# Split VectorE operations in branch 0, and batch statistics of the first MLP layer in two parts

## The diff under test

The three VectorE operations that make features and remainders in a step of branch 0, from step 4 to step 16, are each issued as two: the first two tiles, then the rest; the semaphore is raised by the second. The copy of the last quarter of the sums is issued as two halves of the hidden channels. Once the first two quarters of the batch are transposed, VectorE takes the first layer's statistics of that half of the batch; the other half follows when the rest is there, and `bn_aggr` joins the two. In every layer the column of the negated gain is no longer made: the shift is formed as (bias - mean - bias) times the scale, plus beta.

```diff
-        stats = sb("stats", [CH, OC, 6])
+        stats = sb("stats", [CH, OC, 2, 6])
         mean_var = sb("mean_var", [CH, OC, 2])
-        norm = sb("norm", [CH, 5, OC])
+        norm = sb("norm", [CH, 4, OC])
...
             for t in range(BT):
                 act.wait_ge(acc_done, t + 1)
-                act.activation(h0_b[:, t, :], acc[t][:, 0:HIDDEN], ACT.Copy).then_inc(h0_copied, 1)
+                for a, b in ([(0, HIDDEN)] if t < BT - 1 else [(0, HIDDEN // 2), (HIDDEN // 2, HIDDEN)]):
+                    act.activation(h0_b[:, t, a:b], acc[t][:, a:b], ACT.Copy).then_inc(h0_copied, 1)
...
-            def product(br, kind, J, s, T, R, from_chip):
-
-                dst = feat[0:R, s, 0:T, :]
-                if kind == "diag":
-                    a, b = opA[0:R, 0:T, :], opC[0:R, 0:T, :]
-                elif J == 1:
-                    a = proj_t[:, br, 0:1, :].to_broadcast([P, T, BATCH])
-                    b = opB[:, s, 0:T, :]
-                elif J == 2:
-                    dst = dst.rearrange("p (r i) b -> p r i b", i=2)
-                    a = proj_t[:, br, 0:2, :].unsqueeze(1).to_broadcast([P, 2, 2, BATCH])
-                    b = opB[:, s, 0:2, :].unsqueeze(2).to_broadcast([P, 2, 2, BATCH])
-                else:
-                    a = proj_t[:, br, 0:J, :]
-                    b = emb_t[:, J % 2, :].unsqueeze(1) if from_chip else opB[:, s, 0:1, :]
-                    b = b.to_broadcast([P, T, BATCH])
-                dve.tensor_tensor(dst, a, b, ALU.mult).then_inc(feat_ready, 1)
+            def product(br, kind, J, s, T, R, from_chip, parts):
+
+                for a, b in parts:
+                    dst = feat[0:R, s, a:b, :]
+                    if kind == "diag":
+                        first, second = opA[0:R, a:b, :], opC[0:R, a:b, :]
+                    elif J == 1:
+                        first = proj_t[:, br, 0:1, :].to_broadcast([P, b - a, BATCH])
+                        second = opB[:, s, a:b, :]
+                    elif J == 2:
+                        r, rr = a // 2, b // 2
+                        dst = dst.rearrange("p (r i) b -> p r i b", i=2)
+                        first = proj_t[:, br, 0:2, :].unsqueeze(1).to_broadcast([P, rr - r, 2, BATCH])
+                        second = opB[:, s, r:rr, :].unsqueeze(2).to_broadcast([P, rr - r, 2, BATCH])
+                    else:
+                        first = proj_t[:, br, a:b, :]
+                        second = emb_t[:, J % 2, :].unsqueeze(1) if from_chip else opB[:, s, 0:1, :]
+                        second = second.to_broadcast([P, b - a, BATCH])
+                    last = dve.tensor_tensor(dst, first, second, ALU.mult)
+                last.then_inc(feat_ready, 1)
...
+                parts = [(0, 2), (2, T)] if br == 0 and n0 <= GATE_AFTER else [(0, T)]
...
-                    product(br, kind, J, s, T, R, n0 == FROM_CHIP)
+                    product(br, kind, J, s, T, R, n0 == FROM_CHIP, parts)
                     dve.wait_ge(w_hi_ready, n0 + i + 1)
-                    dve.tensor_tensor(w_lo[0:R, s, 0:T, :], w_raw[0:R, s, 0:T, :],
-                                      w_hi[0:R, s, 0:T, :].bitcast(fp32), ALU.subtract).then_inc(w_lo_ready, 1)
+                    for a, b in parts:
+                        last = dve.tensor_tensor(w_lo[0:R, s, a:b, :], w_raw[0:R, s, a:b, :],
+                                                 w_hi[0:R, s, a:b, :].bitcast(fp32), ALU.subtract)
+                    last.then_inc(w_lo_ready, 1)
                     dve.wait_ge(feat_hi_ready, n0 + i + 1)
-                    dve.tensor_tensor(feat_lo[0:R, s, 0:T, :], feat[0:R, s, 0:T, :],
-                                      feat_hi[0:R, s, 0:T, :].bitcast(fp32), ALU.subtract).then_inc(feat_lo_ready, 1)
+                    for a, b in parts:
+                        last = dve.tensor_tensor(feat_lo[0:R, s, a:b, :], feat[0:R, s, a:b, :],
+                                                 feat_hi[0:R, s, a:b, :].bitcast(fp32), ALU.subtract)
+                    last.then_inc(feat_lo_ready, 1)
...
+            def half_statistics(h, c):
+                return dve.bn_stats(stats[:, c, h, :], bank[4 + c][0:CH, h * BATCH // 2:(h + 1) * BATCH // 2])
+
+            dve.wait_ge(half_turned_ready, 1)
+            for c in range(OC):
+                half_statistics(0, c).then_inc(half_counted, 1)
+
             for layer in range(3):
                 src = bank[4:8] if layer % 2 == 0 else bank[0:4]
 
                 def statistics(c):
                     dve.wait_ge(h_ready, OC * layer + c + 1)
-                    link(dve.bn_stats(stats[:, c, :], src[c][0:CH, :]))
-                    if layer >= 1:
+                    if layer == 0:
+                        dve.wait_ge(half_counted, c + 1)
+                        link(half_statistics(1, c))
+                        parts = stats[:, c, :, :].rearrange("p t s -> p (t s)")
+                    else:
+                        link(dve.bn_stats(stats[:, c, 0, :], src[c][0:CH, :]))
                         dve.wait_ge(root_ready, OC * (layer - 1) + c + 1)
-                    dve.bn_aggr(mean_var[:, c, :], stats[:, c, :]).then_inc(var_ready, 1)
+                        parts = stats[:, c, 0, :]
+                    dve.bn_aggr(mean_var[:, c, :], parts).then_inc(var_ready, 1)
 
                 def scale_and_shift(c):
                     col = lambda q: norm[:, q, c:c + 1]
@@ -990,14 +1013,12 @@
                     dve.wait_ge(var_ready, OC * layer + c + 1)
                     if layer >= 1:
                         dve.wait_ge(act_ready, OC * (layer - 1) + c + 1)
-                    dve.tensor_scalar(col(2), mean_var[:, c, 0:1], bias, bias, ALU.add, ALU.subtract).then_inc(dve_chain, 1)
+                    dve.tensor_scalar(col(2), bias, mean_var[:, c, 0:1], bias, ALU.subtract, ALU.subtract).then_inc(dve_chain, 1)
                     chain[0] += 1
                     dve.wait_ge(root_ready, OC * layer + c + 1)
                     link(dve.reciprocal(col(0), col(0)))
-                    dve.tensor_scalar(col(1), col(0), gain, None, ALU.mult).then_inc(dve_chain, 1)
-                    chain[0] += 1
-                    link(dve.tensor_scalar(col(3), col(0), gain, -1.0, ALU.mult, ALU.mult))
-                    dve.tensor_scalar(col(4), col(2), col(3), beta, ALU.mult, ALU.add).then_inc(norm_ready, 1)
+                    link(dve.tensor_scalar(col(1), col(0), gain, None, ALU.mult))
+                    dve.tensor_scalar(col(3), col(2), col(1), beta, ALU.mult, ALU.add).then_inc(norm_ready, 1)
...
             def turn_sums(t):
-                pe.wait_ge(h0_copied, t + 1)
                 for c in range(OC):
+                    if t == BT // 2:
+                        pe.wait_ge(half_counted, c + 1)
+                    if c % 2 == 0:
+                        pe.wait_ge(h0_copied, t + 1 + (c // 2 if t == BT - 1 else 0))
                     last = pe.transpose(bank[4 + c][0:CH, t * P:(t + 1) * P], h0_b[:, t, c * CH:(c + 1) * CH], ident[:, :])
                     if t == BT - 1:
                         last.then_inc(h_ready, 1)
+                if t == BT // 2 - 1:
+                    last.then_inc(half_turned_ready, 1)
```

More of the change, by code:

```diff
@@ L341, in build @@
         h0_copied = sem("h0_copied")
+        half_turned_ready = sem("half_turned_ready")
+        half_counted = sem("half_counted")
         h_ready = sem("h_ready")
@@ L726, in _ @@
                         act.activation(feat_hi[0:CH, layer, c, :], src[c][0:CH, :], ACT.Relu,
-                                       bias=norm[:, 4, c:c + 1], scale=norm[:, 1, c:c + 1]).then_inc(act_hi_ready, 1)
+                                       bias=norm[:, 3, c:c + 1], scale=norm[:, 1, c:c + 1]).then_inc(act_hi_ready, 1)
                         if c + 1 < OC:
@@ L730, in _ @@
                     act.activation(feat[0:CH, layer % 2, c, :], src[c][0:CH, :], ACT.Relu,
-                                   bias=norm[:, 4, c:c + 1], scale=norm[:, 1, c:c + 1]).then_inc(act_ready, 1)
+                                   bias=norm[:, 3, c:c + 1], scale=norm[:, 1, c:c + 1]).then_inc(act_ready, 1)
             act.wait_ge(y_ps_ready, 1)
```

## The computation

```python
xe = emb[x + OFFSETS[None, :]]                       # 512 x 39 x 16
z = jnp.max(xe, axis=2)
a = relu(relu(z @ sen_w1.T + sen_b1) @ sen_w2.T + sen_b2)
x_sen = a[:, :, None] * xe
# bilinear: p = (v @ W.T)[:, I_IDX] * v[:, J_IDX], for the 741 pairs
x_con = concatenate([bilinear(xe, Wb1), bilinear(x_sen, Wb2)], axis=1)
h = x_con                                            # 512 x 23712
for w, b, g, be in layers:                           # 400, 400, 400
    h = relu(g * (h @ w.T + b - mean) * rsqrt(var + 1e-5) + be)
return h @ mw3.T + mb3
```

## Where the time went without the edit

| | before |
|---|---|
| time, median of 3 | 491.99 us |
| profiled execution | 492.27 us, span 490.4 us |
| TensorE matmuls busy | 479.7 us (98%), granted clock 1.00 |
| VectorE busy | 349.8 us (71%) |
| ScalarE busy | 215.8 us (44%) |
| VectorE product or remainder, branch 0 | 2.29 us for 2048 elements a partition, 1.76 us for 1536 |
| GpSimd busy | 125.1 us (26%), of it 84 gathers 115.4 us, mean 1373 ns |
| TensorE idle, 150 to 165 us | 1.76 us |

### Its profile

How to read it: one execution, slowest core, us unless ns; L and a number is a source line. 1 busy time by engine, 2 the same in 40 slices (tenths; PEclk the granted TensorE clock), 3 DMA queues, 4 the chain that set the end, 5 groups by cost and what they waited for, 6 DMA issues and landing times.

```text
span 490.4 us, 6584 instructions
## 1 busy us (share of the span) xinstructions
PE 479.7 (98%) x2612; PEld 453.9 (93%) x2612; DVE 349.8 (71%) x326; ACT 215.8 (44%) x206; POOL 125.1 (26%) x102
## 2 busy tenths in 40 slices
PE   8999999999998999999999999999999999999997
PEld 5999999989998989999899999999999999999762
DVE  6888878657768865964858867768778776671675
ACT  5874535234344434333534335254434424251564
POOL 6778888878860000000000000000000000000230
DMA  8367888445773571429789885433965542400000
GB/s 205 92 202 244 286 206 280 136 142 169 225 216 113 166 256 55 143 78 303 230 297 348 215 233 181 144 84 132 264 187 178 172 160 88 147 31 1 0 2 0
DMA packets 35690, 81.07 MB, mean 165 GB/s; under 512 B 6050, under 2 KB 9644, under 8 KB 35565
## 3 DMA queue, kind: packets, MB, share of 16 engines
q1 hardware_dynamic: 29361, 73.28, 47.6%
q10 hardware_dynamic: 3616, 6.75, 3.8%
q0 software_dynamic: 2688, 0.69, 1.3%
HBM read 70.41 MB, written 6.62 MB: 157 GB/s over the span
## 4 chain that ended last, share of the span: by engine, by line
PE 58%; POOL 23%; issue 6%; DVE 6%; DMA 3%; ACT 3%; ACTq 0%; SPq 0%; DVEq 0%
POOL rows_b L548 23%; PE looked L1110 9%; PE looked L1111 9%; PE looked L1112 9%; PE distance L1112 9%; PE distance L1110 9%; PE distance L1111 9%; DMA opB<-blocks 2%; DVE feat_lo L961 1%; PE looked L1198 1%; DVE stats L982 1%; DMA rows_b<-in_emb,table_row 1%; DVE feat L846 1%; DVE w_lo L958 1%; ACT feat_hi L701 1%
## 5 line engine op out<-in xcount | busy, mean ns | idle before, releaser
L699 ACT ACTIVATE w_hi<-w_raw 128x1600 fp32r<-128x1600 f32 (+2 forms) x48 | 67.0, 1395 | 162.0 <-PE distance L1112 148.8
L958 DVE TENSOR_TENSOR w_lo<-w_raw,w_hi 128x1600 fp32r<-128x1600 f32 (+2 forms) x48 | 78.8, 1642 | 78.5 <-ACT w_hi L699 78.5
L1110 PE MATMUL looked<-w_hi,feat_hi 128*128 128x400 f32 (+1 forms) x364 | 127.3, 350 | 3.4 <-DVE feat_lo L961 3.1
L1111 PE MATMUL looked<-w_lo,feat_hi 128*128 128x400 f32 (+1 forms) x364 | 125.5, 345 | 0.0
L1112 PE MATMUL looked<-w_hi,feat_lo 128*128 128x400 f32 (+1 forms) x364 | 125.3, 344 | 0.0
L1112 PE MATMUL distance<-w_hi,feat_lo 128*128 128x400 f32 (+1 forms) x364 | 125.1, 344 | 0.0
L1110 PE MATMUL distance<-w_hi,feat_hi 128*128 128x400 f32 (+1 forms) x364 | 125.0, 344 | 0.0
L1111 PE MATMUL distance<-w_lo,feat_hi 128*128 128x400 f32 (+1 forms) x364 | 124.5, 342 | 0.0
L548 POOL DMA_INDIRECT rows_b<-in_emb,table_row x84 | 115.4, 1373 | 25.6 <-issue 25.3
L961 DVE TENSOR_TENSOR feat_lo<-feat,feat_hi 128x2048 fp32r<-128x2048 f32 (+2 forms) x48 | 98.8, 2059 | 1.9 <-ACT feat_hi L701 1.9
L556 POOL TENSOR_TENSOR feat_lo<-feat,feat_hi 100x512 fp32r<-100x512 f32 x6 | 7.7, 1291 | 324.5 <-ACT feat L730 324.5
(11 more groups left out here) (149 smaller groups left out, 299.9 us busy)
## 6 DMA issues: line engine op xcount, KB each, us to landing
w_raw<-in_w SPq DMA_DIRECT2D x30, 800.0 KB, 4.6
w_raw<-in_w SPq DMA_DIRECT2D x20, 600.0 KB, 3.8
opB<-blocks SPq DMA_DIRECT2D x29, 256.0 KB, 4.6
opC<-blocks SPq DMA_DIRECT2D x7, 768.0 KB, 6.0
opB<-blocks SPq DMA_DIRECT2D x7, 512.0 KB, 6.1
blocks<-emb_t ACTq DMA_DIRECT2D x6, 512.0 KB, 3.4
opB<-blocks SPq DMA_DIRECT2D x2, 1024.0 KB, 9.1
blocks<-proj_t ACTq DMA_DIRECT2D x7, 256.0 KB, 3.8
```

The lines of the kernel that those rows point to most:

```text
L699: act.activation(w_hi[0:R, s, 0:T, :], w_raw[0:R, s, 0:T, :], ACT.Copy).then_inc(w_hi_ready, 1)
L958: dve.tensor_tensor(w_lo[0:R, s, 0:T, :], w_raw[0:R, s, 0:T, :], w_hi[0:R, s, 0:T, :].bitcast(fp32), ALU.subtract).then_inc(w_lo_ready, 1)
L1110: pe.matmul(out, hi, w_hi[0:R, s, q, :], start=start, stop=False)
L1111: pe.matmul(out, hi, w_lo[0:R, s, q, :], start=False, stop=False)
```

## Timing with the edit

Faster: a run takes 0.53% less time than it did.

The changed kernel took 488.34 us (median of seven runs, 487.88 to 489.25). Seven runs of the kernel before, beside it, had a median of 490.76 us (489.59 to 492.61). By the medians it is 2.4 us faster; the ratio is 0.9947, 95% interval 0.9927 to 0.9967, which is 2.6 us of 490.76, between 1.6 and 3.6 us. The profiled execution took 487.93 us, its span is 486.1 us.

The account below looks back on a forecast made before the run. TensorE, busy 98% of the span, was taken to bound the kernel. From 491.99 us, less 1.9 for two waits, plus 0.2 for the split, less 1.6 for the tail: 488.7 us, 80% between 486.7 and 491.2.

Parts of the forecast that it names:

- The gate: TensorE's longest wait, 1.8 us, while VectorE idles 2.89 us before its maxima for late gathered rows; both waits together: 1.9 us gain.
- the wait of block 3: TensorE's 0.6 us wait before the transposes of block 3; sooner gathers remove most of it, within the 1.9 us gain.
- How far the gathers advance: GpSimd's gathers, let in sooner between halved VectorE operations, were estimated to end 2 to 4 us sooner.
- a half often just misses the gather's next request: Gathers repeat at best every 1.24 us, a half takes 1.2 us, so a gather often waits for the next end.
- The cost of the split: Additional VectorE instructions cost about 0.1 us each; where feat_lo is late some reaches TensorE: 0.2 us back.
- The tail: The small layers at the end, where engines take turns: split statistics and one dropped operation per chunk save 1.6 us.
- first layer: First layer of the tail: gain capped near 1.1 us by the second layer's products, which run without gaps on TensorE.
- second layer: Second layer of the tail: its own gain is swallowed by its products, which run without gaps on TensorE.
- last part: Last layer of the tail: gives 0.5 us.
- the later chunks of the first layer: Tail chunks after the first: gain about 0.22 us, as ScalarE then limits them.
- The rival, gathers that get no earlier opening and slower steps: Back-to-back halves open nothing earlier; TensorE waits 0.3 us more at some ten steps: 493.4 us; chance of slower 0.04.

## Looking back

### Why the prediction was right, and which term was mis-sized

The main cause of the outcome is twofold. The tail became 1.68 us shorter (32.28 to 30.60 us from the copy of the last quarter of the sums to the last activation; 30.61 us in the kernel with the tail alone changed). And TensorE's wait at the gate, which costs 2.0 us where it occurs, was in none of the four profiles of kernels in which the gathers on GpSimd were helped to end sooner. With VectorE's operations in halves alone, and with VectorE's operations whole but eight gathers taken off GpSimd (plain transfers of other rows in their place), the kernels took 489.74 and 489.15 us beside 491.1 us.

The first part is the surer one in the full change. With the tail alone changed the kernel took 488.31 us, no more than the 488.34 us of the full change, so what the halves add to the new tail is not shown by the medians.

- **The gate, forecast at 1.9 us together with the wait of block 3.** The mechanism was right: gathers let in sooner, VectorE's 2.89 us of idle time ahead of the maxima gone, TensorE's wait gone. In the profiled pair the rounding of the weights on ScalarE, which follows the pace of TensorE, came 0.34 us sooner after the change in step 16 (147.77 and 148.11 us) and 2.34 us sooner in step 18 (163.57 and 165.91 us), so the gate gave 2.0 us. The wait of block 3 gave 0.8 us: from that rounding in step 8 to the one in step 10 the kernel before took 18.56 us and the seven others 17.7 us. Together that is more than 1.9 us for this pair, but too much as an average, and this is the term that was mis-sized. The forecast took the two waits from one profile as the kernel's. But in four profiled executions with whole operations and all gathers the gate's wait was there in two, and the block 3 wait in one. With the halves alone the kernel was 1.4 us faster by the medians. The rest of the 2.65 us by which the pair differs ahead of the tail has other origins: the changed kernel was 0.3 us later at step 4, lost 0.2 us to the split, and waited 0.3 us less near 240 us.
- **How far the gathers advance, forecast at 2 to 4 us.** It was about 5 us from the 37th gather on (77.4 us in place of 82.8 us), and in the profiled pair 8.6 us, as the executions already differed by 4.3 us at the 37th, ahead of nearly everything that was split. That a half often just misses the gather's next request was right in steps 9 to 16, which have three tiles: with halves there alone the stretch took 81.97 us, within the 81.65 to 84.16 us of the kernels with whole operations, and four gathers fitted into 6.53 us with and without them. For steps 4 to 8, four of which have four tiles, it was too pessimistic: halves there gave 4.6 us. No profile shows a gain from this surplus: with halves in steps 9 to 16 the last rows landed at 145.43 us and with halves in all thirteen steps at 140.48 us, and from ScalarE's rounding in step 16 to the one in step 18 both took 15.80 us.
- **The cost of the split, forecast at 0.2 us.** Right: from ScalarE's rounding of the weights at 57 us to the one at 92 us the two kernels split there took 34.66 and 34.68 us, and the six others 34.46 or 34.47 us, 0.2 us less. Two halves took 2.35 us where the whole took 2.29, so an additional instruction cost 0.06 us. The forecast named 0.1 us and gave 2.29 us for 2048 elements and 1.76 us for 1536 as its source, but a straight line through these two has a fixed part of 0.17 us; neither is what a second instruction cost.
- **The tail, forecast at 1.6 us.** Measured 1.68 us: first layer 1.32 us (forecast 1.1), second layer 0.0 us (forecast that it is swallowed by TensorE's products), last part 0.37 us (forecast 0.5). The close total is in part luck, as two errors cancel. The forecast had no term for the copy in two parts, with which the first statistics began 0.74 us after the copy's start in place of 0.98 us. And the later chunks of the first layer followed each other in 1.75 us in place of 2.02 us, 0.27 us less each (forecast 0.22), with ScalarE's three operations a chunk back to back as forecast.
- **The rival, gathers that get no earlier opening and slower steps, 493.4 us**, did not hold: the gathers did advance, and the split cost 0.2 us in all and not 0.3 us at each of ten steps.

So the sum of 3.3 us came out as 2.4 us by the medians. That the forecast time of 488.7 us lies within 0.4 us of the measured 488.34 us is luck in part: the sum started from 491.99 us, the median of three runs, while seven runs had a median of 490.76 us, and this error of 1.2 us made up for the 0.9 us by which the gain was too large. The 61 runs of the kernel before lie in two groups, around 489.75 and 491.81 us. Reckoned from the lower one without any gain at the gate, the changed kernel would take 489.75 - 1.68 + 0.2 = 488.3 us. That fits what was measured, but does not prove that the lower group is the one without the wait.

The Trainium skill, on the page SBUF — State Buffer, section "Who interferes with whom", says that a VectorE instruction with two SBUF inputs contends with a GpSimd instruction that reads SBUF. The trace agrees for a gather that finds a VectorE product at work: it ended 0.82 us after the product each time. The other way round the trace shows no delay: the product that began at 119.71 us, while a gather was in progress until 120.61 us, took 1.75 us, the same as one at 151.52 us with no gather about.

What stays open: why a last gather that began 1 us later (143.08 against 142.13 us) landed 2.9 us later (148.33 against 145.40 us). Of this, 0.65 us is the longer gather itself (1.59 against 0.94 us), behind a VectorE operation, and 1.3 us came after its end, where no run says why. Open is also what makes the gathers differ by up to 4 us between executions by the time of the 37th, and what divides the runs of the kernel before into two groups. The gate's wait is as long as the groups are far apart, but a profiled execution without it, with one operation of the tail left out, took 490.47 us, and the 0.84 us of that operation put back give 491.3 us, in the upper group. TensorE waited 1.6 us near 240 us there, for features whose operand came late from memory; this wait was between 0.1 and 1.6 us in the eight profiles, and the forecast had no term for it.

### What to carry to other kernels

Before a wait in one profile is priced, look at how the run times of that kernel are spread, and profile it more than once: where the times spread by as much as the wait is long, the wait may come and go, and removing it pays only its share. Do not take the groups of times for the wait itself without such profiles, as another wait can be of the same size. Where one engine can take its turn only at the ends of another's instructions, what counts is whether such an end falls where it asks, not how short the instructions are; work out the rhythm of both before splitting, and split only where an end is gained. And a fix of this kind needs only as much lead as makes the wait vanish: halves in the last eight steps alone gave 489.50 us and halves in all thirteen 489.74 us. Where a change has two parts, measure each alone and both: here the new tail alone had the median of the whole change.

### What the hardware showed that was not expected

- A gather of 128 rows of 64 bytes keeps GpSimd 0.94 us when VectorE is not in its way, with 0.30 us to the next. Beside a VectorE operation with two SBUF inputs it ends 0.82 us after that operation (0.81 to 0.82 us for every lengthened gather from 50 us on, in the five traces read for it), even if the next operation of VectorE follows at once, and that next operation is not lengthened (1.75 us beside a gather and without one).
- `bn_stats` over 256 columns took 0.43 us and over 512 columns 0.70 us, so two halves cost 0.16 us more than the whole; `bn_aggr` over two sets took 0.21 us in place of 0.18 us.
- The gathers reached the 37th between 57.46 and 61.76 us over the profiles of kernels that hardly differ up to there.
